# Attention and gated FFN on one core: one load for the probabilities, weights in quarters, a later transpose of y

**Profiler page.** The page is one execution under the profiler, slowest core; times in us unless marked ns, Lnnn a source line. Parts: engine busy times, 40 slices in busy tenths (PEclk is TensorE's granted clock), DMA queues, the critical chain, the costliest instruction groups (busy, mean ns, idle before and its releaser), DMA issues.

```text
span 739.6 us, 10880 instructions
## 1 busy us (share of the span) xinstructions
PE 684.2 (93%) x3368; PEld 566.3 (77%) x3368; DVE 454.1 (61%) x735; ACT 349.4 (47%) x881; POOL 300.6 (41%) x259
## 2 busy tenths in 40 slices
PE   6999999989998899999988999999889999888785
PEld 4888888767887688888876878787778888777563
DVE  4652235547775576766755666675656778767554
ACT  3343324635464456545534554564346545645311
POOL 3243001623453235434423452372237422657764
PEclk9999999999999999999999999999989999999997
DMA  9566457776578886755987777558977675543311
GB/s 322 204 220 241 171 206 245 229 201 201 176 206 231 238 250 193 214 172 166 237 248 208 209 211 212 161 177 248 245 208 208 172 206 167 175 144 120 96 43 43
DMA packets 92941, 144.70 MB, mean 196 GB/s; under 512 B 17448, under 2 KB 50216, under 8 KB 91872
## 3 DMA queue, kind: packets, MB, share of 16 engines
q1 hardware_dynamic: 92896, 144.20, 65.0%
HBM read 91.60 MB, written 52.56 MB: 195 GB/s over the span
## 4 chain that ended last, share of the span: by engine, by line
issue 40%; PE 34%; POOL 19%; DVE 3%; DMA 2%; ACT 1%; SPq 0%; POOLq 0%; ACTq 0%; DVEq 0%
PE bank L1054 20%; POOL p_low L440 9%; PE bank L1168 7%; POOL wq_pair L448 3%; POOL wo_pair L454 3%; PE bank L1153 2%; POOL y L465 2%; PE bank L1244 1%; PE bank L1203 1%; DMA raw_a<-in_L_xattn_Wv 1%; PE bank L1195 1%; DVE stats L774 1%; DVE acc L871 1%; DMA p_low<-p_park 1%; PE bank L1063 1%
## 5 line engine op out<-in xcount | busy, mean ns | idle before, releaser
L440 POOL TENSOR_TENSOR p_low<-p_low,p_high 128x1024 fp32r<-128x1024 f32 x64 | 154.5, 2414 | 295.7 <-ACT p_high L531 295.6
L1168 PE MATMUL bank<-wo_pair,oT 128*128 128x512 f32 x768 | 190.5, 395 | 1.8 <-DVE oT L771 1.4
L1054 PE MATMUL bank<-xT,wq_pair 128*128 128x512 f32 x768 | 187.8, 395 | 0.0
L1054 PEld LDWEIGHTS bank<-xT,wq_pair 128*128 128x128 f32 x768 | 142.0, 190 | 27.8
L1168 PEld LDWEIGHTS bank<-wo_pair,oT 128*128 128x128 f32 x768 | 140.0, 189 | 29.0 <-issue 1.9
L531 ACT ACTIVATE oT<-bank 128x512 fp32r<-128x512 f32 x64 | 38.3, 598 | 201.4 <-DVE bank L879 201.4
L614 ACT ACTIVATE prob<-bank,nmax 128x256 f32<-128x256 f32 x256 | 118.8, 470 | 18.3 <-DVE nmax L849 17.9
L864 DVE STREAM_TRANSPOSE p_turned<-prob 128x512 f32<-128x512 f32 x128 | 91.1, 711 | 54.8 <-ACT prob L614 53.9
L1054 PEld LDWEIGHTS bank<-kg,qT 128*128 128x128 f32 x768 | 109.5, 191 | 10.6 <-DVE qT L842 0.9
L1054 PE MATMUL bank<-kg,qT 128*128 128x256 f32 x768 | 112.6, 284 | 0.7 <-DVE qT L842 0.7
L849 DVE TENSOR_REDUCE nmax<-bank 128x2 f32<-128x512 f32 x128 | 87.6, 685 | 33.8 <-PE bank L1054 33.7
(11 more groups left out here) (87 smaller groups left out, 601.2 us busy)
## 6 DMA issues: line engine op xcount, KB each, us to landing
p_park<-p_turned SPq DMA_DIRECT2D x64, 512.0 KB, 5.9
p_low<-p_park SPq DMA_DIRECT2D x256, 128.0 KB, 3.0
r_all<-r_park SPq DMA_DIRECT2D x64, 256.0 KB, 4.1
v_park<-v_stage SPq DMA_DIRECT2D x8, 1024.0 KB, 4.8
raw_a<-in_L_xattn_Wq SPq DMA_DIRECT2D x8, 1024.0 KB, 9.7
raw_b<-in_L_xattn_Wo SPq DMA_DIRECT2D x8, 1024.0 KB, 10.1
k_park<-k_stage SPq DMA_DIRECT2D x8, 1024.0 KB, 3.9
kg<-k_park SPq DMA_DIRECT2D x32, 256.0 KB, 5.8
```

The lines of the kernel that those rows point to most:

```text
L440: nc.gpsimd.tensor_tensor(part, part.bitcast(fp32), p_high[:, :].rearrange("p i c q -> p (i c q)"), ALU.subtract).then_inc(p_lo, 1)
L1054: last = nc.tensor.matmul(dst, left(a, c), right(b, c), start=(n == 0), stop=(n == 3 * chunks - 1))
L1168: last = nc.tensor.matmul(wo_bank[:, :], oT[:, s, h, :], wo_pair[:, w, h, :], start=((s, w) == TERMS[0] and h == 0), stop=((s, w) == TERMS ...
```

**Old kernel.**

- time, median of 3 runs: 743.09 us (742.22 to 744.78)
- profiled execution: 741.45 us, span 739.6 us
- TensorE matmul busy: 684.2 us (93%)
- VectorE busy: 454.1 us (61%)
- ScalarE busy: 349.4 us (47%)
- GpSimd busy: 300.6 us (41%)
- moved by DMA: 144.70 MB, mean 196 GB/s

**Reference program.**

```python
def attention(latents, context, Wq, Wk, Wv, Wo):
    hidden = concatenate([context, latents], axis=1)
    q = (latents @ Wq).reshape(8, 128, 4, 8, 128)
    k = (hidden @ Wk).reshape(8, 256, 4, 128)
    v = (hidden @ Wv).reshape(8, 256, 4, 128)
    attn = softmax(einsum('bqhgd,bkhd->bhgqk', q, k) / sqrt(128))
    out = einsum('bhgqk,bkhd->bqhgd', attn, v).reshape(8, 128, 4096)
    return out @ Wo

def ffn(x, weight, bias, gate_w, in_channel_scale, out_channel_scale):
    xf = x.reshape(-1, 512)
    routing = softmax(xf @ gate_w.T)
    out = xf * (routing @ in_channel_scale) @ sign(weight).T * (routing @ out_channel_scale) + bias
    return out.reshape(x.shape)

x = x + attention(layernorm(x), ctx_4096, Wq, Wk, Wv, Wo)
x = x + ffn(layernorm(x), ...)
```

**Patch.** SP's order in a step becomes: the load of the next step's probabilities, the store two steps ahead, the load of the reciprocal sums, then the weights and the keys and values. The load of the probabilities becomes one transfer in place of four; for that the keys' order within 128 is changed from (block, row) to (row, block), in p_park and in the parked keys. Weights are loaded in four pieces of 256 KB in several steps. In the last quad the transpose of y stands behind the whole output projection, and the logits, the gate and the FFN of that batch move to the step after; two small operations of GpSimd change places.

```diff
...
-        p_park = nc.dram_tensor("p_park", (4, P, NB * QH * 32), fp32).ap()
+        p_park = nc.dram_tensor("p_park", (4, QB, P, KC * QH * 32), fp32).ap()
...
-            def load_wq(g, quad):
+            def load_wq(g, quad, c):
                 cols = bass.ds(g * (QUADS * QH * P) + quad * QH * P, QH * P)
-                sp.dma_start(raw_a[:, :, :], wq_v[:, :, cols]).then_inc(wq_in, 16)
-            def load_wo(g, quad):
-                heads = bass.ds(g * (QUADS * QH) + quad * QH, QH)
-                sp.dma_start(raw_b[:, :, :], wo_v[:, heads, :]).then_inc(wo_in, 16)
+                sp.dma_start(raw_a[:, c, :], wq_v[:, c, cols]).then_inc(wq_in, 16)
+            def load_wo(g, quad, h):
+                head = bass.ds(g * (QUADS * QH) + quad * QH + h, 1)
+                sp.dma_start(raw_b[:, h, :], wo_v[:, head, :].rearrange("p a n -> p (a n)")
+                             ).then_inc(wo_in, 16)
             def load_kv(g, b):
...
                     sp.wait_ge(turned[p], steps(g, qd, t + 1))
-                sp.dma_start(p_park[t % 4], p_turned[:, t % 2].rearrange("p k h q -> p (k h q)")
+                sp.dma_start(p_park[t % 4].rearrange("i (r j) e -> (i r) (j e)", j=QB),
+                             p_turned[:, t % 2].rearrange("p k h q -> p (k h q)")
                              ).then_inc(p_parked[t % 2], 16)
...
                     sp.wait_ge(av_ready, steps(g, qd, t - 1))
-                rows = p_park[t % 4].rearrange("(i r) e -> r i e", r=32)
-                for j in range(QB):
-                    sp.dma_start(
-                        words(p_low[32 * j:32 * (j + 1), t % 2]).rearrange("r i c q -> r i (c q)"),
-                        rows[:, :, j * KC * QH * 32:(j + 1) * KC * QH * 32]).then_inc(p_in[t % 2], 16)
+                sp.dma_start(words(p_low[:, t % 2]).rearrange("p i c q -> p i (c q)"),
+                             p_park[t % 4].rearrange("i p e -> p i e")).then_inc(p_in[t % 2], 16)
+            def fetch_r(g, qd, t, first=False):
...
                 load_kv(0, b)
-            for t in range(LEAD - 1):
-                park_p(0, 0, t)
-                fetch_p(0, 0, t, first=True)
-                load_kv(0, LEAD + 1 + t)
-            for b in range(2 * LEAD, B):
+            park_p(0, 0, 0)
+            fetch_p(0, 0, 0, first=True)
+            fetch_r(0, 0, 0, first=True)
+            park_p(0, 0, 1)
+            for b in range(LEAD + 1, B):
                 load_kv(0, b)
             def step(g, qd, t, last):
                 final = last and qd == QUADS - 1
-                ahead = None if final and t + LEAD - 1 >= B else step_after(g, qd, t, LEAD - 1)
-                if ahead:
-                    park_p(*ahead)
-                if t == 1 and not final:
-                    sp.wait_ge(wo_lo, count(g, QH, qd, QH))
-                    load_wo(*quad_after(g, qd, 1))
-                if t == 3 and not final:
+                first = g == 0 and qd == 0 and t == 0
+                if not (final and t + 1 >= B):
+                    fetch_p(*step_after(g, qd, t, 1), first)
+                if not (final and t + LEAD - 1 >= B):
+                    park_p(*step_after(g, qd, t, LEAD - 1))
+                if not (final and t + 1 >= B):
+                    fetch_r(*step_after(g, qd, t, 1), first)
+                if not final:
+                    for h in {1: (0, 1), 5: (2,), 6: (3,)}.get(t, ()):
+                        sp.wait_ge(wo_lo, count(g, QH, qd, QH))
+                        load_wo(*quad_after(g, qd, 1), h)
                     ng, nqd = quad_after(g, qd, 1)
-                    sp.wait_ge(wq_lo, count(ng, QH, nqd, QH))
-                    if last:
-                        sp.dma_start(raw_a[:, :, :], ffn_w.rearrange("(c p) n -> p c n", p=P)
-                                     ).then_inc(ffn_in, 16)
-                    else:
-                        load_wq(*quad_after(g, qd, 2))
+                    for c in {2: (0, 1), 3: (2,), 4: (3,)}.get(t, ()):
+                        sp.wait_ge(wq_lo, count(ng, QH, nqd, QH))
+                        if last:
+                            sp.dma_start(raw_a[:, c, :], ffn_w[c * P:(c + 1) * P, :]).then_inc(ffn_in, 16)
+                        else:
+                            load_wq(*quad_after(g, qd, 2), c)
                 if qd == QUADS - 1 and not last:
...
                     load_kv(g + 1, t)
-                if ahead:
-                    fetch_p(*ahead)
             def group(g, last):
...
                     copy(k_stage[:, u % 2, :, HI, :, kc, :],
-                         proj_bank[n % 2][:, :].rearrange("p (b j t) -> p b j t", b=HALF, j=QB)
+                         proj_bank[n % 2][:, :].rearrange("p (b r j) -> p b j r", b=HALF, j=QB)
                          ).then_inc(proj_hi, 1)
...
             def p_half(g, qd, t, first=False):
-                act.wait_ge(p_in[t % 2], 16 * QB * pairs(g, qd, t))
+                act.wait_ge(p_in[t % 2], 16 * pairs(g, qd, t))
                 if not first:
...
             def final_step(t):
                 g, qd = G - 1, QUADS - 1
+                if t >= 2:
+                    yt_copy(t - 2)
                 o_half(g, qd, t)
                 if t >= 2:
-                    routet_copy(t - 2)
+                    gate_exp(t - 2)
                 if t + LEAD < B:
                     exps(g, qd, t + LEAD, 0)
+                if t >= 2:
+                    routet_copy(t - 2)
                 if t + 1 < B:
                     p_half(g, qd, t + 1)
+                if t + LEAD < B:
+                    exps(g, qd, t + LEAD, 1)
                 if t >= 2:
                     oscale_copy(t - 2)
-                yt_copy(t - 1)
-                if t >= 2:
                     z_half(t - 2)
-                if t + LEAD < B:
-                    exps(g, qd, t + LEAD, 1)
-                gate_exp(t - 1)
             def group(g, last):
...
-            routet_copy(B - 2)
-            oscale_copy(B - 2)
-            z_half(B - 2)
-            yt_copy(B - 1)
-            gate_exp(B - 1)
-            routet_copy(B - 1)
-            oscale_copy(B - 1)
-            z_half(B - 1)
+            for b in (B - 2, B - 1):
+                yt_copy(b)
+                gate_exp(b)
+                routet_copy(b)
+                oscale_copy(b)
+                z_half(b)
...
                     subtract(k_stage[:, u % 2, :, LO, :, kc, :],
-                             proj_bank[n % 2][:, :].rearrange("p (b j t) -> p b j t", b=HALF, j=QB),
+                             proj_bank[n % 2][:, :].rearrange("p (b r j) -> p b j r", b=HALF, j=QB),
                              k_stage[:, u % 2, :, HI, :, kc, :]).then_inc(proj_lo, 1)
             def q_rest(g, qd, u):
...
             def final_step(t):
...
                 o_scale(g, qd, t)
+                if t >= 2:
+                    gate_max(t - 2)
+                o_rest(g, qd, t)
                 if t + LEAD < B:
                     row_max(g, qd, t + LEAD, 0)
-                o_rest(g, qd, t)
+                if t >= 2:
+                    gate_route(t - 2)
+                if t >= 3:
+                    ffn_scale(t - 3)
                 if t + LEAD < B:
                     turn(g, qd, t + LEAD, 0)
-                if t >= 3:
-                    ffn_scale(t - 3)
+                    row_max(g, qd, t + LEAD, 1)
                 if t >= 2:
...
                 if t + LEAD < B:
-                    row_max(g, qd, t + LEAD, 1)
+                    turn(g, qd, t + LEAD, 1)
+                    row_recip(g, qd, t + LEAD)
                 if t >= 2:
                     z_rest(t - 2)
-                gate_max(t - 1)
-                if t + LEAD < B:
-                    turn(g, qd, t + LEAD, 1)
-                    row_recip(g, qd, t + LEAD)
-                gate_route(t - 1)
                 accumulate(g, qd, t)
...
+            gate_max(B - 2)
+            gate_route(B - 2)
             ffn_scale(B - 3)
+            ffn_norm(B - 1)
             z_make(B - 2)
             z_rest(B - 2)
-            ffn_norm(B - 1)
             gate_max(B - 1)
...
             def final_step(t):
...
                 attend(g, qd, t)
+                if t >= 2:
+                    logits(t - 2)
                 if t + LEAD < B:
                     scores(g, qd, t + LEAD, 0)
-                if t >= 2:
-                    route_transpose(t - 2)
                 if t >= 3:
...
                 if t >= 2:
-                    channel_scales(t - 2)
+                    route_transpose(t - 2)
                 if t + LEAD < B:
                     scores(g, qd, t + LEAD, 1)
-                if t >= 3:
-                    y_transpose(t - 1)
                 project_out(g, qd, t, (0, 1))
-                if t < 3:
-                    y_transpose(t - 1)
-                else:
-                    logits(t - 1)
+                if t >= 2:
+                    channel_scales(t - 2)
                 project_out(g, qd, t, (2, 3))
-                if t < 3:
```

(26 more changed lines are left out.)

**After the run.** Run time went down by 4.1%.

The kernel after takes 711.83 us (median of 4 runs, 710.25 to 713.39); beside it the kernel before took 742.65 us. The ratio is 0.9585, with a 95% interval of 0.955 to 0.962: about 31 us less. The profiled execution has a span of 709.2 us (before 739.6).

What follows compares the result with a forecast made beforehand. The prediction took TensorE to bound the kernel, so that only its gaps could be won back. Its terms were 743.1 - 12 (attention) - 6 (last quad) + 2 (tail) = 727 us, range 714 to 743.

Steps and rivals of the forecast that it cites:

- by itself is off the path: SP's issue of the probabilities: one load instead of four was claimed to lie off the path, with no gain of its own.
- The forecast for the attention: Attention: about half of TensorE's 23.7 us of waiting for probabilities goes, -12 us; the rest stays, as bytes are the same.
- The reading of the gaps: TensorE's gaps in the attention: probabilities queued behind other transfers, such as the 1 MB load of raw_a landing in 11.2 us.
- the later transpose of y: Last quad: GpSimd works behind TensorE, taking 6 us from the 6.4 us of waiting for y and 5.5 us for routeT.
- The tail: End of the kernel: gating of the last block but one falls behind the last step, delaying the last transpose, +2 us.
- The way to slower: Probabilities' load: one 512 KB load lands several us later, TensorE waits in most steps, about 752 us; slower overall 0.13.

**Why the prediction had the direction right and the size wrong.**

- **The main cause of the outcome.** SP, which issues all transfers in order, was too slow for TensorE. In the kernel before one turn of its loop (store the turned probabilities, issue keys and values, wait for that store to land, issue four loads, issue the sums) took 9.23 us on average in the 24 steps that load keys and values, against TensorE's step of 8.28 us. 6.44 us of a turn went by until the store had landed. SP waited 260.5 us in all for its own stores, and TensorE waited 23.7 us for probabilities. In the kernel after the loop fits into the step (8.28 us; the store lands in 4.14 us), SP waits 70.3 us for stores, and TensorE's waits are 2.7 us. The 24 turns are 22.9 us shorter in sum, and the profiled spans show 23.5 us won up to the last quad. The link is shown from both sides: with eight loads in place of four, the same bytes, a turn took 10 to 11 us and the kernel 829.6 us.
- **The step that failed.** The prediction said that one load in place of four "by itself is off the path", and that half of the waiting stays because the bytes are the same. The kernel before with the one load alone (and the order of the keys that it needs) took 723.6 us instead of 744.2, with TensorE's waits for the probabilities down from 23.7 to 4.0 us; with eight loads of the same bytes it took 829.6 us instead of 745.9. The loads were on the path, because their issues and the landing of the store ahead of them were the loop that paced the steps. Fewer issues are not even needed for most of it: four loads, each over all 128 partitions, in the new order of the keys, took 728.9 us, so 15.3 of the 20.6 us came without an issue less, with quarters that land in 2.4 instead of 3.0 us and stores that land in 5.3 instead of 5.9 us. Why they land sooner stays open. The forecast for the attention was -12 us, half of the waiting, and no row stood behind the half; 23.5 us were won.
- **The reading of the gaps.** The prediction saw probabilities queued behind 1 MB weight loads. Weights in quarters alone, in the kernel before, did help (733.6 us instead of 744.2), but with whole weights put back into the kernel after it took 709.3 us, no more than the kernel after (711.8). The loads of the probabilities were not what quarters relieved: they landed in 3.0 us with quarters as without. The turns of SP's loop were (8.63 instead of 9.23 us in the 24 steps), though how quarters shorten them is in part open. The load of the reciprocal sums, put behind the next store, is a clearer case of other bytes in the way of the store, which then lands in 5.73 instead of 6.44 us in those steps: 734.9 us with that alone in the kernel before, but 707.7 us with it taken out of the kernel after. SP's new order of probabilities and weights is, but for the sums, the old cycle cut at another place.
- **Why the parts don't add up.** One load, weights in quarters and late sums alone won 20.6, 10.6 and 9.3 us, and each taken out of the kernel after by itself cost nothing that can be measured (712.2, 709.3 and 707.7 us). Each shortens the same loop, and below TensorE's 8.3 us a shorter one is worth nothing. One load and the new last quad together gave 711.4 us, the time of the whole change.
- **The last quad.** Forecast for the later transpose of y were -6 us of waiting and +2 us at the end; measured, the last quad fell from 105.1 to 98.2 us, and the kernel after with the old last quad took 719.4 us. The mechanism held: the waits for y are gone, those for routeT fell from 5.5 to 0.7 us, and 5.3 us of waits for the gate, which was not forecast, came in their place. The tail was sized too large: the last projection ended 20.7 us before the end in the kernel before (718.9 of 739.6) and 21.05 us in the kernel after (688.15 of 709.2), +0.35 us.
- **What was given back.** In the last steps before the last quad VectorE's subtraction for the signs of the FFN's weights collides with an operation of GpSimd and takes 2.88 us, three times; in the kernel before VectorE came first, and it took 0.69 us. With these sign steps at a later place in VectorE's order the kernel took 705.4 us, beside 711.4 us for the kernel after: about 6 us of the gain were given back.
- **The way to slower** that was named, a single load of 512 KB that lands several us later than four of 128 KB, did not come: it lands in a median of 4.9 us, and from the first issue of the four to the last landing it took 4.7 us.

**What to carry to other kernels.**

An engine that only issues transfers is a pipeline stage too: add up its loop, issues and waits for its own transfers, and compare it with the step. A queue that waits longest for a transfer which it issued itself, and then finds the next data ready, is late: here it paced the rest. Once the loop fits, further relief is worth nothing, and the next limit (here two engines that block each other) is worth looking for in the trace after the change.

**What had not been expected of the hardware.**

- One issue of probabilities took SP about as long for 512 KB (0.37 us) as for 128 KB (0.44 us, 1.74 us for four) or 64 KB (0.45 us, 3.61 us for eight).
- A 128 KB load of probabilities over 128 partitions landed in 2.3 to 2.4 us, over 32 partitions in 3.0 us.
- A VectorE operation on two SBUF tiles that started 0.06 us behind a 2.39 us operation of GpSimd took 2.88 us instead of 0.69 us.
- The kernel before scattered between 727.6 and 752.5 us over all sets, the kernel after between 709.3 and 713.4. That a loop at the edge of the step makes the difference would fit, but was not tested.
